# One attention-and-experts kernel: three orders rewritten by hand (SyncE's transfers, a ScalarE cast, TensorE's value products)

## What was changed

Three orders are rewritten; no instruction is added or removed. SP loads `x_t` of a batch right behind the regroup of pair 0 of the batch before it, and `x1_out` moves behind the regroups of pairs 4 and 5; the loop over batches is cut at another place, and its last turn is written out. ACT casts the first head's `q_hi` right behind `query_evac`, ahead of the exponentials of block 2, where it stood behind them. PE issues two value products together after block 2, ahead of the third query product; in step 6, where the latents follow, that query product stays ahead of them.

```diff
-            for p in range(4):
+            def rows_in(b, made):
+                sp.wait_ge(proj[1], made)
+                sp.dma_start(x_t[:], t["xT"][:, :, bass.ds(b * SEQ, SEQ)]).then_inc(xt_loaded, 16)
+
+            regroup(Item(sp, 0, 0))
+            rows_in(1, 1)
+            for p in range(1, 6):
                 regroup(Item(sp, 0, p))
...
-            with sp.Fori(0, BATCH - 1) as b:
-
-                nb, made = sp.snap(b + 1), sp.snap(b + 2)
-                sp.wait_ge(proj[1], nb)
-                sp.dma_start(x_t[:], t["xT"][:, :, bass.ds(nb * SEQ, SEQ)]).then_inc(xt_loaded, 16)
-                for p in range(4, PAIRS):
+            def batch(b, nb, made, more):
+
+                for p in range(6, PAIRS):
                     regroup(Item(sp, b, p))
-                for p in range(4):
+                regroup(Item(sp, nb, 0))
+                if more:
+                    rows_in(made, made)
+                for p in range(1, 4):
                     regroup(Item(sp, nb, p))
                 sp.wait_ge(z_set, made)
                 sp.dma_start(x_b[:], t["x"][nb]).then_inc(x_loaded, 16)
+                for p in range(4, 6):
+                    regroup(Item(sp, nb, p))
                 x1_out(b, made)
+
+            with sp.Fori(0, BATCH - 2) as b:
+                batch(b, sp.snap(b + 1), sp.snap(b + 2), True)
+            batch(BATCH - 2, BATCH - 1, BATCH, False)
...
-            for p in range(4, PAIRS - 1):
-                regroup(Item(sp, last, p))
+            regroup(Item(sp, last, PAIRS - 2))
...
                     if k == 1:
                         if Q is not None:
                             query(Q, 0)
+                    if k == 2:
+                        if latents is not None:
+                            query(Q, 1)
                         if T is not None:
                             values_of(T, 0)
-                    if k == 2:
-                        if Q is not None:
+                            values_of(T, 1)
+                        if Q is not None and latents is None:
                             query(Q, 1)
-                        if T is not None:
-                            values_of(T, 1)
...
                     if k == 2 and Q is not None:
                         query_evac(Q)
+                        query_high(Q, 0)
...
-                        if Q is not None:
-                            query_high(Q, 0)
```

## The computation

```python
q = (x @ wq_a_w + wq_a_b) @ wq_b_w + wq_b_b        # 16 heads, 128 plain + 64 rotated columns
ckv = x @ wkv_a_w + wkv_a_b
kv = (compressed_kv @ wkv_b_w + wkv_b_b)           # per head: key part, value part
scores = jnp.einsum('bqhd,bkhd->bhqk', qf, kf) / math.sqrt(V_HD)
probs = jax.nn.softmax(scores.astype(jnp.float32), axis=-1)
out = jnp.einsum('bhqk,bkhd->bqhd', probs, v) ; out = out @ wo_w + wo_b
x = _layernorm(x + out) ; x = _layernorm(x + ffn(x))
```

## The kernel as it stood

| what | value |
| --- | --- |
| median of 3 runs | 1351.28 us (1350.61 to 1352.27) |
| the profiled execution | 1353.33 us, of which its span is 1351.5 us |
| mean granted PE clock | 0.967 of full speed |
| PE busy | 1209.0 us, 89% of the span |
| DVE busy | 1038.7 us, 77% |
| ACT, POOL busy | 699.2 us (52%), 691.5 us (51%) |
| PE waiting for regrouped probabilities | 38.3 us, 14 times |

### Its profile

The page is one execution under the profiler, slowest core; times in us unless marked ns, Lnnn a source line. Parts: engine busy times, 40 slices in busy tenths (PEclk is TensorE's granted clock), DMA queues, the critical chain, the costliest instruction groups (busy, mean ns, idle before and its releaser), DMA issues.

```text
span 1351.5 us, 18873 instructions
## 1 busy us (share of the span) xinstructions
PE 1209.0 (89%) x5680; PEld 790.8 (59%) x5680; DVE 1038.7 (77%) x1382; ACT 699.2 (52%) x1582; POOL 691.5 (51%) x510
## 2 busy tenths in 40 slices
PE   6889999899899989998998999899874999999996
PEld 4545555455455545554554555455442888888885
DVE  2688989799788969887896989698855466766764
ACT  2456555465556545654554555465534445445442
POOL 1355566555655555574555566555623244444354
PEclk8899999999999989998999999899997999999998
DMA  6277677677757776776777576677784011001100
GB/s 246 47 165 187 143 178 176 167 171 171 192 137 182 168 189 138 179 180 153 166 167 202 137 177 172 160 170 177 190 207 146 16 48 47 30 32 47 47 32 32
DMA packets 107405, 188.15 MB, mean 139 GB/s; under 512 B 29800, under 2 KB 67056, under 8 KB 106736
## 3 DMA queue, kind: packets, MB, share of 16 engines
q1 hardware_dynamic: 107376, 187.80, 56.4%
HBM read 44.06 MB, written 9.44 MB: 40 GB/s over the span
## 4 chain that ended last, share of the span: by engine, by line
PE 32%; DVE 23%; issue 17%; POOL 11%; SPq 10%; ACT 4%; DMA 3%; DVEq 0%; POOLq 0%; ACTq 0%
SPq L328 8%; DVE arena L935 8%; DVE neg_max L983 4%; PE s_bank L605 3%; PE s_bank L607 3%; PE s_bank L606 3%; POOL q_lo L1204 3%; POOL roped L1209 3%; PE u_bank L467 3%; PE s_bank L503 2%; DVE roped L926 2%; DMA arena<-arena 2%; DVE rot L920 2%; PE s_bank L504 2%; PE s_bank L505 2%
## 5 line engine op out<-in xcount | busy, mean ns | idle before, releaser
L763 ACT ACTIVATE arena<-s_bank,neg_max 128x512 f32<-128x512 f32 x512 | 347.4, 684 | 249.3 <-DVE neg_max L983 248.3
L983 DVE TENSOR_REDUCE neg_max<-s_bank 128x2 f32<-128x1024 f32 x256 | 308.7, 1206 | 105.5 <-PE s_bank L505 103.7
L935 DVE STREAM_TRANSPOSE arena<-arena 128x1024 f32<-128x1024 f32 x256 | 315.5, 1232 | 16.8 <-DMA arena<-arena 16.6
L1204 POOL TENSOR_TENSOR q_lo<-roped,q_hi 128x512 fp32r<-128x512 f32 x128 | 166.5, 1300 | 284.3 <-ACT q_hi L727 284.3
L467 PE MATMUL u_bank<-arena,v_lat 128*64 128x512 f32 x1024 | 267.8, 624 | 38.4 <-DMA arena<-arena 38.3
L503 PE MATMUL s_bank<-k_hi,q_hi 128*128 128x512 f32 x512 | 231.0, 451 | 33.5 <-POOL q_lo L1204 32.6
L503 PEld LDWEIGHTS s_bank<-k_hi,q_hi 128*128 128x128 f32 x512 | 98.3, 192 | 196.2 <-issue 113.0
L505 PE MATMUL s_bank<-k_hi,q_lo 128*128 128x512 f32 x512 | 205.6, 401 | 0.0
L504 PE MATMUL s_bank<-k_lo,q_hi 128*128 128x512 f32 x512 | 205.3, 401 | 0.0
L1243 POOL TENSOR_TENSOR u_lo<-arena,u_hi 128x512 fp32r<-128x512 f32 x64 | 89.8, 1403 | 166.3 <-ACT u_hi L828 165.4
L437 PE MATMUL q_bank<-cq,wq_split 128*128 128x512 f32 x384 | 128.9, 417 | 22.8 <-DVE v_next L914 10.9
(11 more groups left out here) (147 smaller groups left out, 2151.9 us busy)
## 6 DMA issues: line engine op xcount, KB each, us to landing
arena<-arena SPq DMA_DIRECT2D x1024, 128.0 KB, 2.3
inv_b<-inv_scratch SPq DMA_DIRECT2D x128, 128.0 KB, 3.4
x_t<-in_xT SPq DMA_DIRECT2D x8, 512.0 KB, 4.6
x_b<-in_x SPq DMA_DIRECT2D x8, 512.0 KB, 4.5
x_scratch<-z SPq DMA_DIRECT2D x8, 512.0 KB, 2.7
x_t<-x_scratch SPq DMA_DIRECT2D x8, 512.0 KB, 3.8
x_b<-x_scratch SPq DMA_DIRECT2D x8, 512.0 KB, 3.3
out<-z SPq DMA_DIRECT2D x8, 512.0 KB, 3.2
```

What stands on the lines that cost most here:

```text
L763: e = act.activation(probs[:, k % 2, m * SEQ:(m + 1) * SEQ], s_bank[k % 2][:, m], ACT.Exp, bias=neg_max[:, S.buf, j:j + 1], accum_out=sums ...
L935: dve.transpose(rows[:, k // 2, 8 * (k % 2):8 * (k % 2) + 8], probs[:, k % 2].rearrange("p (a g c) -> p a g c", a=8, g=4)).then_inc(turned ...
L983: dve.tensor_reduce(neg_max[:, S.buf, 2 * k:2 * k + 2], s_bank[k % 2][:], AX.X, ALU.max, negate=True).then_inc(rowmax[k], 1)
L1204: pool.tensor_tensor(q_lo[:, Q.buf, h], roped[:, h], q_hi[:, Q.buf, h].bitcast(F32), ALU.subtract)\
```

## A guess before measuring

The prediction saw no single bound: waits for `q_lo`, DVE, POOL and step 6's regroup. Gains of 38.9, 5.9, 10.9, 9.7, 4.9, 1.2, 3.9 less 1.5 sum to 74; 1353.33 became 1279.3, less 2.05 for the median: 1277 us, range 1261 to 1310.

## Timing with the edit

Faster: a run takes 6.1% less time than it did.

| | before | changed |
| --- | --- | --- |
| median | 1350.94 us (1349.93 to 1352.27, 4 runs) | 1270.45 us (1268.18 to 1272.29, 4 runs) |
| the profiled execution, its span | 1353.33, 1351.5 us | 1272.29, 1270.5 us |
| mean granted PE clock | 0.967 | 0.975 |

The ratio is 0.9394 (95% interval 0.937 to 0.9418): 80.5 us less. The forecast was 1277, its range 1261 to 1310.

A forecast was written before the change was run, and what follows sets the result against it.

The forecast's parts named there:

- Step 6: Stall at the regroup goes: 16.6 us a step, 38.9 us won in six; last batch's becomes plain, 5.9 won.
- The cover: Time between a regroup's landing and the value product needing it: 1.0 us, 0.6 behind the load of `x_t`.
- The plain step: Steps 1 and 2: PE sets the length, 12.55 us for 13.33; fourteen such steps win 10.9 us.
- the ring through the cast: Plain step: POOL's rotation, ACT's late `q_hi` cast, POOL's `q_lo`, PE's next block 0; PE waits 0.40 us at its end.
- Steps 3 to 5: DVE's work limits steps 3 and 4 (27.65 us), POOL's chain step 5 (13.6): 41.25 together, 9.7 us won in seven.
- Steps 7 and 0: DVE, busy 174.06 of 175.89 us, keeps its work; 28.5 us for 29.31, 4.9 us won in six pairs.
- Batch 0: Steps 1 to 5 of the first batch: two plain steps at 0.75 and three others, together 3.9 us won.
- The tail: At the end, the regroup of pair 6 comes about 1.5 us late and ACT waits for weights: 1.5 us lost.
- (a): PE's clock falls after a 2.1 us wait in step 4: +12 to +23, 1289 to 1300 us; chance 0.15.
- (b): SP does not catch up, a regroup wait stays in step 6 or 3: 1300 to 1322 us; chance 0.12.
- (c): More is won: DVE's waits in steps 3 and 4 shrink too, plain steps 12.4: 1255 to 1262 us; chance 0.07.
- (d): Slower: block 2's exponentials wait behind the cast for POOL's rotation; 1355 to 1370 us; chance 0.04.

The follow-up runs named there:

- SP+ACT: The changed kernel with PE's order put back as before, so SP's and ACT's orders only: 1285.02 us, ratio 0.9496 to the kernel before.
- the second trace: The changed kernel itself, nothing altered, measured and traced again beside other kernels on one chip: 1270.16 us.

## Afterwards

### Why the prediction came near, and where its steps failed

*Step 6* was right: 16.82 us on the mean for 16.6, the last batch's 12.57 for 12.55; 37.6 and 5.9 for 38.9 and 5.9. SP's order alone shows that it is the cause. The cover was reckoned from the later value product (6.65 for 5.32), and SP+ACT bears that out: with the old 5.32 and steps of 12.9 the same sum leaves no cover (18.2 - 12.9 = 5.3), and PE waits in 20 places. What failed is the 0.6 of cover behind `x_t`, with its 0.3 for the load ahead of a regroup: in step 3 of five batches PE waits 0.3 to 1.5 us, and the waits sum to 11.5, not under 5. Moving that load ends all but one of 0.4.

*The plain step*: 12.50 for 12.55, no wait for `q_lo`, PE the bound, the cast 9.94 us into the step for 10.0. The path is right, but its number is in part luck. The 0.17 us that was taken off PE's work is a wait of the weight load (PEld) that PE's matmuls cover: PE's own work was 12.93, not 12.76, and with ACT's order alone the step is 12.93. The grouping then saves 0.42, not 0.22; the two slips cancel. The 11.7 us (10.9 predicted) have two bounds: ACT alone wins 5.3 of them, PE alone nothing, both together 11.7. PE's saving is worth something only once the ring through the cast is shorter than PE's own work.

*Steps 3 to 5* were mis-sized: 15.0 for 9.7. Two choices failed there. "Halfway" between DVE's order and PE's for steps 3 and 4 gave 27.65, measured 26.5 to 27.3 (28.7 once in the second trace); PE's wait for `rot` in step 4, put at 2.1 us, was 0.5 to 0.9. The late cast had held these steps: ACT's order alone wins all of it (16.8), and the load of `x_t` costs some of it again in step 3.

*Steps 7 and 0* were mis-sized: 11.5 for 4.9, and 2.2 for 1.2 in batch 0. The failed step is the sentence that nothing takes work from DVE, which stood at 174.06 busy of 175.89 us. Part of that busy time was no work. In the kernel before, DVE's two `k_lo` calls ran into POOL's rotation of the second head:

```profile
519.14 1.29 POOL L1213 TENSOR_TENSOR roped<-roped,rope 64x512 f32<-64x512 f32 x1
519.69 2.99 DVE L908 SCALAR_TENSOR_TENSOR k_lo<-k_rope,k_hi 64x512 fp32r<-64x512 f32 x2
520.51 1.63 POOL L1215 TENSOR_TENSOR roped<-roped,rot 64x512 f32<-64x512 f32 x1
```

They take 2.99 us together; apart from POOL, 2 x 0.69. The Trainium skill (SBUF — State Buffer, "SBUF: two separate sides") says that DVE, in an operation with two SBUF inputs, and POOL share a port pair that the first to start holds for its whole instruction. The trace agrees: a POOL operation of this shape takes 1.28, and L1215 took 1.63 as it began inside the first `k_lo`. ACT's earlier cast moves POOL's rotation ahead of these calls (716 for 1388 ns; 709 with ACT's order alone), but into the first `k_lo` (1262 for 736 ns). Holding the two apart and nothing else is worth 4.8 us of these steps. The rest of the 11.5 I put down to the shorter ring of ACT's order, which is inferred from what is left and not shown. In the changed kernel the blocked time has in part only moved: the two `k_lo` rows and `k_rope` (the TENSOR_TENSOR that writes it, 7.1 before and 9.8 us now) sum to 31.3 us over the span for 35.2, so how much of the 11.5 belongs to each when both act stays open.

*Batch 0*, steps 1 to 5, came out at 4.4 for 3.9, but half of it need not be the change's. The kernel with POOL held apart, whose orders there are those of before, takes 68.8 for 71.0: the trace of the kernel before has a step 3 of 15.3 us at a clock of 0.89 in that batch, the trace with POOL apart one of 13.2 at 1.00.

*The tail* was mis-sized: 8.2 us lost for 1.5. The failed step is "about 1.5 us late" for the regroup of pair 6: SP begins it 3.1 us later, and its landing, for which the term had nothing, is 2.5 later still (4.3 for 1.8). The prediction had taken 0.3 us for a 512 KB transfer ahead of a regroup, read from one place; measured as here, from the end of the last issue to PE's start, that place has 2.0 us (489.02 to 491.02). By the ring order that the prediction weighed against it (the Trainium skill, DMA: Bandwidth & Descriptors, "Queues, rings and completion order") a regroup should land later behind such a load; here the trace agrees, by 4.3 against 1.8 us. What differs, as I read it, is the load on the DMA engines ahead of it: a share of 0.67 in the step before the place that I read the earlier trace rows, where SP had stood still, and 0.88 in the last batch's step 6. That reading was not tried by itself.

*The rivals.* (a) did not happen: step 4 keeps a clock of 1.00, its wait being short. (b) did not happen in step 6, though SP+ACT shows how near it was; in step 3 it did in one of seven batches of the second trace (16.25 us at 0.89). (c) held in part: steps 3 and 4 gave more. (d) holds in one step: in step 5 block 0 of the next step waits 1.12 us for block 2's exponentials behind the cast (447.02 in the timeline). The total came within 7 us since the two gains that were set too low (5.3 and 7.6) stood against what was set too high: 6.7 us in the tail and 1.3 in step 6. That closeness is luck; single parts were off by up to 7.6 us.

### What to carry to other kernels

Take a change of several orders apart on the chip: here one order won nothing alone (PE in plain steps) and yet made room for another's gain, by asking for a transfer later. When steps get shorter, look at what issues and carries the transfers (SP about 12 us of 12.5, a DMA share of up to 0.90): a load that was free before now delays the regroup behind it, so it belongs into the longest steps. And do not take a busy share of 99% for work: look whether the same instruction, of the same shape, is shorter elsewhere in the trace.

### What was unexpected of the hardware

DVE's `k_lo` on 64 rows, with two inputs in SBUF, took 0.69 us alone and up to 1.69 beside POOL, and POOL's 1.28 became 1.63; a delay moved on POOL or ACT can so change DVE's "work". A short wait for a transfer may or may not be followed by the low clock: in step 6 of SP+ACT a wait of 1.3 us left the clock at 1.00, in its step 3 one of 2.0 us came with 0.90; with PE's order alone, step 6 kept 1.00 with waits of 1.67 and 1.82 us in two batches and fell to 0.91 and 0.92 with 1.66 and 1.72 in two others.
